# Turning each round's attention peaks with four 32x32 transposes on VectorE instead of a matmul through PSUM

## Chip, cores and metric

The kernel runs on all 8 cores of one Trainium2 chip, as one launch. Its time is the device time, in microseconds (us), of the slowest core.

## What is computed

A transformer layer on an input `x` of 4 x 2048 tokens with 256 channels: layer norm, then 16-head attention with a clipped relative position bias, and beside it a feed-forward part with weights reduced to signs and one scale per row. Both are added to `x`:

```python
xn = layernorm(x)
energy = einsum('bhqd,bhkd->bhqk', q, k) + bias[rel]      # 16 heads of 16 channels
att = softmax(energy / (sqrt(256) * temp), axis=-1)
attention = einsum('bhqk,bhkd->bhqd', att, v) @ Wp + bp
ffn = gelu(xn @ binarize(w1).T + b1) @ binarize(w2).T + b2
return x + attention + ffn
```

The change concerns the softmax: the largest energy of each query (its peak) is taken off before the exponential.

## The kernel before, in words

Two cores share a batch. Each has 1024 queries and all 2048 keys, and works through 32 rounds: 16 heads times two chunks of 512 queries. A round h has these parts, and every engine takes its own part of them from one common list (`ORDER`, lines 88 to 122, one letter per step), in the order of that list:

- **m**, 16 maxima. TensorE (`max_unit`, line 593) multiplies 128 queries by 512 keys into one PSUM bank. VectorE (`reduce_unit`, line 1033) reduces the bank to one maximum per query: line 1048, or line 1045 where the bias varies and is added on the way.
- **k**, the peak. VectorE (`take_peak`, line 1050) reduces the 16 maxima of each query row to its peaks, four columns of 128 queries. GpSimd (`split_peak`, line 1261) scales them by -1/2^15 and splits them into a high and a low float16 part with three small operations (lines 1267 to 1269), into `peak_parts`, 128 x 8.
- **T**, the turn. TensorE (`turn_peak`, line 665) multiplies `peak_parts` with an identity matrix, so that the 128 x 8 values become 8 rows of 128 in a PSUM bank. VectorE (`take_turned`, line 1055) casts them to `peak_rows` in SBUF (line 1060). SyncE (`load_peak`, line 456) waits for that cast and issues two DMAs (line 463), which put the rows beside the queries in `q_stack`.
- **X**, 8 pairs of score tiles. TensorE (`scores`, line 617) multiplies keys by queries, now with the rows of the peaks, so the peak is already off. ScalarE takes the exponential (line 834). The first X of a round waits for the two DMAs of its peaks.
- **P**, four value products (`times_v`, line 640, matmuls of line 651), then **a**, **d** and **S**, which copy, split and sum what they gave. VectorE divides (lines 1070 and 1072).

Between these stand the steps of the feed-forward part and of later heads' projections. The rounds overlap in the list: maxima of round h + 1 stand among the exponentials of round h.

The letters m, T, S and O (and J, in the last projection) share three PSUM banks in turn. `schedule()` (line 182) gives each such step its place in the rotation, and the letters that do so are those of `IN_SLOT` (line 179). Before TensorE fills a place it waits until VectorE is done with the step three places earlier (`max_slot`, line 588):

```python
def max_slot(place):
    at_least(pe, unit_done, place - 2)
    return MAX_BANKS[place % 3]
```

So TensorE is at most three of these steps ahead of VectorE. `peak_parts` and `peak_rows` have two halves, used by even and odd rounds.

Of the kernel before, what the change touches and what calls it, by code (L numbers as in the profile page):

```python
# [15 lines left out]
F16 = mybir.dt.float16  # L16
# [3 lines left out]
P = 128  # L20
# [10 lines left out]
TPC = CHUNK // P  # L31
# [35 lines left out]
MAX_BANKS = (0, 1, 2)  # L67
RING_BANKS = (3, 5)
PAIR = 2
ATT_BANK = 7  # L70
X_BANKS = (0, 2, 3, 3)
PREP_BANKS = (7, 5, 6)
FREE_BANK = 4
SPLIT_ORDER = "kqv"
# [101 lines left out]
    "O": [("o_turn", 0, 0), ("o_turn", 1, 0), ("o_turn", 0, 1)],  # L176
    "J": [("project", 0, j, k) for j in range(2) for k in range(KT)],
}
IN_SLOT, IN_RING = "mTSO", "XlAHy"


def schedule():
# [23 lines left out]
STEPS = schedule()  # L206

EXP_DONE = {t: a[0] + 1 for k, a in STEPS if k == "exp" for t in a[1]}
TURNED = {a[1]: a[0] + 1 for k, a in STEPS if k == "turn"}
ALPHA_DONE = [a[0] + 1 for k, a in STEPS if k == "alpha"][0]  # L210
MAX_DONE = {a[1]: a[0] + 1 for k, a in STEPS if k == "max"}
HID_DONE = {(a[1], a[2]): a[0] + 1 for k, a in STEPS if k == "hidden"}
# [11 lines left out]
def at_least(engine, sem, value):  # L224

    if value > 0:
        engine.wait_ge(sem, value)


def build(nc, x, wq, bq, wk, bk, wv, bv, wp, bp, tab, temperature, w1t, b1, w2t, b2, out):  # L230
    with ExitStack() as ctx:
        def sb(name, shape, dt=F32):
            return ctx.enter_context(nc.sbuf_tensor(name, shape, dt))

        def sem(name):
            return ctx.enter_context(nc.semaphore(name))
# [6 lines left out]
        ident16 = sb("ident16", [P, P], F16)  # L243
# [33 lines left out]
        peaks = sb("peaks", [P, 2, TPC, CHUNKS])  # L277
        peak = sb("peak", [P, 2, TPC])
        peak_rest = sb("peak_rest", [P, 2, TPC])
        peak_parts = sb("peak_parts", [P, 2, 2, TPC], F16)  # L280
        peak_rows = sb("peak_rows", [2 * TPC, 2, P], F16)
        rden = sb("rden", [P, 2, TPC])


# [47 lines left out]
        ps = ctx.enter_context(nc.psum_tensor("ps", [P, 8, CHUNK], F32))  # L332
# [22 lines left out]
        bias_loaded = [sem(f"bias_loaded{s}") for s in range(2)]  # L355
        bias16_loaded = [sem(f"bias16_loaded{s}") for s in range(2)]
        unit_ready, unit_done = sem("unit_ready"), sem("unit_done")
        peak_ok, peak_split = sem("peak_ok"), sem("peak_split")
        peak_loaded = [sem(f"peak_loaded{s}") for s in range(2)]
        ring_ready, ring_taken = sem("ring_ready"), sem("ring_taken")  # L360
        pv_done, att_copied, att_split = sem("pv_done"), sem("att_copied"), sem("att_split")
# [23 lines left out]
        def _(sp):  # L385
# [70 lines left out]
            def load_peak(h):  # L456

                n, c = head_round(h)
                sp.wait_ge(unit_done, TURNED[h])
                for half in range(2):  # L460
                    rows = slice(HALF * half + SROWS, HALF * half + MROWS)
                    dst = q_stack[rows, n % SLOTS, c * CHUNK:(c + 1) * CHUNK].rearrange("a (t p) -> a t p", p=P)
                    sp.dma_start(dst, peak_rows[:, h % 2, :]).then_inc(peak_loaded[h % 2], 16)

# [19 lines left out]
            for kind, args in STEPS:  # L486
                if kind == "load_first":
                    load_first(*args)
                elif kind == "load_w1":
                    load_w1(*args)  # L490
                elif kind == "load_w2":
                    load_w2(*args)
                elif kind == "store_bias":
                    store_bias(*args)
                elif kind == "store_bias16":
                    store_bias16(*args)
                elif kind == "load_rows":
                    load_all_rows()
                elif kind == "stack":
                    load_stack(*args)  # L500
                elif kind == "bias":
                    load_bias(*args)
                elif kind == "bias16":
                    load_bias16(*args)
                elif kind == "turn":
                    load_peak(args[1])

            for c in range(QCHUNKS):
                for j in range(2):
# [6 lines left out]
        def _(pe):  # L516
            def turn_x(i, t):
# [6 lines left out]
                if i < 2:  # L524
                    pe.matmul(ps[:, X_BANKS[i], t * P:(t + 1) * P], ident[:, :], ident[:, :], start=True, stop=True)
                pe.wait_ge(xn_ok, TPC * i + t + 1)
# [61 lines left out]
# [4 lines that stand above are left out]
# [70 lines left out]
                                         fold16[:, :], start=part == 0, stop=part == 1)  # L662
                last.then_inc(unit_ready, 1)

            def turn_peak(place, h):
                bank = max_slot(place)
                pe.wait_ge(peak_split, h + 1)
                pe.matmul(ps[0:2 * TPC, bank, 0:P], peak_parts[:, h % 2].rearrange("p a t -> p (a t)"), ident16[:, :],
                          start=True, stop=True).then_inc(unit_ready, 1)

            def late_qk(place, i, part):

                what, c = LATE[i]
# [70 lines left out]
            for kind, args in STEPS:  # L744
                if kind == "turn_bias":
                    turn_bias(*args)
                elif kind == "turn_x":
                    turn_x(*args)
                elif kind == "spread_bound":
                    spread_bound(*args)  # L750
                elif kind == "early_qk":
                    early_qk(*args)
                elif kind == "max":
                    max_unit(*args)
                elif kind == "exp":
                    scores(*args)
                elif kind == "pv":
                    times_v(*args)
                elif kind == "sum":
                    sum_att(*args)  # L760
                elif kind == "turn":
                    turn_peak(*args)
                elif kind == "v":
                    values(*args)
                elif kind == "late":
                    late_qk(*args)
                elif kind == "alpha":
                    alphas(*args)
                elif kind == "hidden":
                    hidden(*args)  # L770
                elif kind == "y":
                    ffn_out(*args)
                elif kind == "o_turn":
                    turn_o(*args)
                elif kind == "project":
                    project_o(*args)
# [138 lines left out]
        def _(dve):  # L915
# [136 lines left out]
                at_least(dve, peak_split, h - 1)  # L1052
                dve.tensor_reduce(peak[:, h % 2, :], peaks[:, h % 2], AX.X, ALU.max).then_inc(peak_ok, 1)  # L1053

            def take_turned(place, h):

                dve.wait_ge(unit_ready, place + 1)
                if h >= 2:
                    dve.wait_ge(peak_loaded[h % 2], 16 * 2 * (h // 2))
                dve.tensor_copy(peak_rows[:, h % 2, :],  # L1060
                                ps[0:2 * TPC, MAX_BANKS[place % 3], 0:P]).then_inc(unit_done, 1)

            def divide(place, h):

# [54 lines left out]
            for kind, args in STEPS:  # L1119
                if kind == "largest_small":  # L1120
                    largest_small(*args)
                elif kind == "largest":
                    largest(*args)
                elif kind == "inverse":
                    inverse(*args)
                elif kind == "factors":
                    factors(*args)
                elif kind == "largest_v":
                    largest_v(*args)
                elif kind == "value_factors":  # L1130
                    value_factors(*args)
                elif kind == "moments":
                    moments_of(*args)
                elif kind == "weigh":
                    weigh(*args)
                elif kind == "x_low":
                    take_low(*args)
                elif kind == "split_w":
                    split_w(*args)
                elif kind == "part_of":  # L1140
                    part_of(*args)
                elif kind == "max":
                    reduce_unit(*args)
                elif kind == "peak":
                    take_peak(*args)
                elif kind == "turn":
                    take_turned(*args)
                elif kind == "att_split" and args[0] == ROUNDS - 1:
                    split_last_att()
                elif kind == "sum":  # L1150
                    divide(*args)
                elif kind == "scales":
                    hidden_scales()
                elif kind == "o_turn":
                    take_o(*args)
                elif kind == "project" and args[-1] == KT - 1:
                    take_projected(*args[:-1])

        @block.gpsimd
        def _(pool):  # L1160
# [12 lines left out]

            pool.memset(all_ones[:, :], 1.0)
            pool.memset(zero_col[:, :], 0.0)
            for m in (ident, ident16, flip16):
                pool.memset(m[:, :], 0.0)
            pool.memset(bias32[:, :, VARIED:TAB], 0.0)
# [22 lines left out]
            near, rest = bias32[:, :, 0:VARIED], tab_in  # L1201
# [59 lines left out]
            def split_peak(h):  # L1261

                pool.wait_ge(peak_ok, h + 1)
                if h >= 2:
                    pool.wait_ge(unit_done, TURNED[h - 2])
                rest, parts = peak_rest[:, h % 2, :], peak_parts[:, h % 2]
                link(pool.tensor_scalar(rest, peak[:, h % 2, :], -1.0 / ONE, None, ALU.mult))  # L1267
                link(pool.tensor_copy(parts[:, 0, :], rest))
                pool.tensor_tensor(parts[:, 1, :], rest, parts[:, 0, :], ALU.subtract).then_inc(peak_split, 1)
# [96 lines left out]
```

## Time and profile before

| | us |
|---|---|
| median of 3 runs (lowest to highest) | 430.64 (430.62 to 430.70) |
| the profiled execution's own time | 426.75 |
| its span, on core 5, the slowest | 425.0 |
| spans of the eight cores | 418.3 to 425.0 |

The profile is that of core 5. Times in the trace count from the start of its span; the 1.75 us between span and time lie around it. Engines are named PE (TensorE matmuls), PEld (TensorE weight loads, which start as soon as the waits ahead of a matmul are over), DVE (VectorE), ACT (ScalarE), POOL (GpSimd) and SPq (SyncE's queue of DMA issues). An L with a number is a line of the kernel. A row with x4 stands for four instructions of one kind, and its time runs from the first one's start to the last one's end. What stands in brackets is the idle time of the engine just before, and what ended it. The ends of matmuls are modelled, and so PE can be shown as busy while TensorE in fact waits.

### The profile page before, as it was taken

How to read it: one execution, taken by the hardware profiler on the slowest of the kernel's cores; microseconds unless marked ns; L12 is line 12 of the kernel's file. 1: busy time of each engine (PE TensorE's matmuls, PEld its weight loads, DVE VectorE, ACT ScalarE, POOL GpSimd, SP SyncE). 2: the span in 40 equal slices, each digit the busy share in tenths (PEclk: the TensorE clock that was granted, in tenths of full speed). 3: DMA queues.
4: the chain of work that ended last, by engine and by line, in shares of the span. 5: the costliest groups of instructions: out<-in, count | busy, mean ns of one | idle time of the engine just before them, and what ended most of it. 6: DMA issues, size and time to landing. Idle time of an engine off the chain costs nothing.

```text
span 425.0 us, 8472 instructions; the slowest of 8 cores (418.3 to 425.0 us)
## 1 busy us (share of the span) xinstructions
PE 406.0 (96%) x2983; PEld 144.3 (34%) x2983; DVE 377.2 (89%) x813; ACT 354.7 (83%) x390; POOL 196.6 (46%) x259
## 2 busy tenths in 40 slices
PE   6679989999999999999999999999999999999996
PEld 6544623242232322232333333232322323432334
DVE  4987989977999999999999999999999999989423
ACT  1787677876999999999887989999999998789970
POOL 8374008432734862836220267576642650267220
PEclk9899989997999999999999999999999999999999
DMA  6522441274031211260304210424060212300002
GB/s 186 188 80 48 127 121 64 40 137 111 2 96 32 38 62 39 47 166 4 63 1 125 66 34 5 89 63 126 2 171 17 55 35 39 88 1 2 3 1 100
DMA packets 26371, 28.41 MB, mean 67 GB/s; under 512 B 5092, under 2 KB 19048, under 8 KB 26328
## 3 DMA queue, kind: packets, MB, share of 16 engines
q1 hardware_dynamic: 26328, 27.86, 26.1%
q8 instruction: 24, 0.39, 0.4%
q14 instruction: 19, 0.16, 0.1%
HBM read 20.23 MB, written 1.20 MB: 50 GB/s over the span
## 4 chain that ended last, share of the span: by engine, by line
PE 79%; DVE 8%; ACT 6%; issue 3%; DMA 2%; POOL 1%; SPq 0%; ACTq 0%; POOLq 0%; DVEq 0%
PE ps L651 27%; PE ps L606 19%; PE ps L627 14%; ACT exps L834 4%; PE ps L635 3%; PE ps L557 3%; PE ps L715 2%; PE ps L736 2%; PE ps L661 2%; PE ps L716 2%; PE ps L699 2%; DVE peaks L1048 1%; DVE stats L928 1%; PE ps L700 1%; DMA q_stack<-q_part 1%
## 5 line engine op out<-in xcount | busy, mean ns | idle before, releaser
L1048 DVE TENSOR_REDUCE peaks<-ps 128x1 f32<-128x512 f32 x448 | 282.1, 683 | 12.2 <-PE ps L606 9.1
L834 ACT ACTIVATE exps<-ps,exp_scale 128x1024 f32<-128x1024 f32 x256 | 268.7, 1115 | 17.6 <-PE ps L627 12.6
L651 PE MATMUL ps<-exps,v_ones 128*32 128x512 f32 x1024 | 138.1, 611 | 0.3 <-ACT exps L834 0.2
L606 PE MATMUL ps<-k_stack,q_stack 48*128 48x512 f16 x512 | 133.9, 388 | 1.0 <-DVE peaks L1048 0.4
L627 PE MATMUL ps<-q_stack,k_stack 50*128 50x512 f16 x512 | 110.1, 386 | 2.1 <-ACT exps L834 1.4
L606 PEld LDWEIGHTS ps<-k_stack,q_stack 48*128 48x128 f16 x512 | 37.0, 93 | 112.0 <-DVE peaks L1048 77.3
L1267 POOL TENSOR_SCALAR peak_rest<-peak 128x4 f32<-128x4 f32 x32 | 7.0, 220 | 123.8 <-DVE peak L1053 113.9
L1171 POOL TENSOR_TENSOR early<-early,zero_col 128x512 f16<-128x512 f32 x31 | 32.2, 1038 | 39.4 <-ACT early L844 22.1
L1045 DVE CUSTOM_DVE_ANT_0 ps<-ps,bias_max 128x512 f32<-128x512 f32 x64 | 42.9, 712 | 1.4 <-PE ps L606 0.8
L627 PEld LDWEIGHTS ps<-q_stack,k_stack 50*128 50x128 f16 x512 | 26.1, 94 | 42.7 <-ACT exps L834 32.8
L1240 POOL TENSOR_TENSOR early<-early 128x512 f16<-128x512 f32 x31 | 35.9, 1158 | 2.4
L651 PEld LDWEIGHTS ps<-exps,v_ones 128*32 128x32 f32 x1024 | 20.4, 108 | 40.6 <-issue 35.8
L844 ACT ACTIVATE early<-ps 128x512 f32<-128x512 f32 (+1 forms) x32 | 19.2, 598 | 1.7 <-PE ps L651 1.2
L1277 POOL TENSOR_TENSOR early<-early,hid_inverse 128x512 f32<-128x512 f32 x16 | 16.6, 1038 | 6.1 <-ACT qk_val L884 6.1
L1281 POOL TENSOR_TENSOR hid_parts<-early,hid_parts 128x512 f16<-128x512 f32 x16 | 18.5, 1158 | 0.7
L1171 POOL TENSOR_TENSOR hid_parts<-early,zero_col 128x512 f16<-128x512 f32 x16 | 16.6, 1039 | 0.7
L635 PE MATMUL ps<-bias_exp,flip 128*128 128x128 f16 (+1 forms) x128 | 16.8, 255 | 0.0
L715 PE MATMUL ps<-sign,hid_parts 128*128 128x256 bf16 x64 | 15.0, 275 | 0.0
L716 PE MATMUL ps<-sign,hid_parts 128*128 128x256 bf16 x64 | 14.8, 272 | 0.0
L1221 POOL TENSOR_TENSOR k_part<-qk_val,k_part 128x512 f16<-128x512 f32 x8 | 9.7, 1208 | 10.8 <-ACT k_part L805 5.5
L875 ACT ACTIVATE early<-ps,b_col,gelu_scale 128x512 f32<-128x512 f32 x16 | 11.6, 773 | 2.7 <-PE ps L700 2.5
L661 PEld LDWEIGHTS ps<-fold,early 128*128 128x128 f16 x256 | 9.3, 96 | 12.9 <-DVE peaks L1048 8.3
(151 smaller groups left out, 404.5 us busy)
## 6 DMA issues: line engine op xcount, KB each, us to landing
bias_max<-bias_dram SPq DMA_DIRECT2D x16, 640.0 KB, 4.3
bias_exp<-bias_dram SPq DMA_DIRECT2D x16, 256.0 KB, 3.8
x_in<-in_x SPq DMA_DIRECT2D x4, 512.0 KB, 8.5
q_stack<-q_part SPq DMA_DIRECT2D x30, 64.0 KB, 2.4
k_stack<-k_part SPq DMA_DIRECT2D x30, 64.0 KB, 2.3
k_stack<-k_part SPq DMA_DIRECT2D x34, 32.0 KB, 2.0
q_stack<-q_part SPq DMA_DIRECT2D x34, 32.0 KB, 2.2
hid_parts<-in_w1t SPq DMA_DIRECT2D x1, 1024.0 KB, 11.1
```

The costliest lines, as they stand in the source:

```text
L606: pe.matmul(ps[:, max_slot(place), :], q_stack[rows, n % SLOTS, queries], k_stack[rows, n % SLOTS, pair * CHUNK:(pair + 1) * CHUNK], start ...
L627: last = pe.matmul(ps[:, bank + half, :], k_stack[rows, n % SLOTS, i * P:(i + 1) * P], q_stack[rows, n % SLOTS, c * CHUNK:(c + 1) * CHUNK] ...
L635: last = pe.matmul(ps[:, bank + half, 0:width], flip16[:, :], bias_exp[:, n % 2, 2 * half + part, 2 * P - width:2 * P], start=False, stop= ...
L651: last = pe.matmul(ps[g * VCOLS:(g + 1) * VCOLS, ATT_BANK, :], v_ones[:, key_tile, n, :], exps[:, tile % RING, :], start=quad == 0, stop=q ...
L715: pe.matmul(dst, hid_high[:, m, cols], sign2[:, m, :], start=m == 0, stop=False)
L716: last = pe.matmul(dst, hid_low[:, m, cols], sign2[:, m, :], start=False, stop=m == HT - 1)
L834: act.activation(exps[:, at:at + len(tiles), :], ps[:, bank:bank + len(tiles), :], ACT.Exp, scale=exp_scale[:, 0:1]).then_inc(ring_taken, 1)
L844: act.activation(to, ps[:, ATT_BANK, :], ACT.Copy).then_inc(att_copied, 1)
L1045: dve.tensor_tensor_reduce(out=src, in0=src, in1=near, scale=1.0, scalar=-3.0e38, op0=ALU.add, op1=ALU.max, accum_out=into).then_inc(unit_ ...
L1048: dve.tensor_reduce(into, src, AX.X, ALU.max).then_inc(unit_done, 1)
L1171: return pool.tensor_tensor(to, what, zero_col[:, 0:1].to_broadcast([P, what.shape[1]]), ALU.add)
L1240: pool.tensor_tensor(att_parts[:, 1, :], att, att_parts[:, 0, :], ALU.subtract).then_inc(att_split, 1)
```

## The change

The turn no longer uses TensorE or PSUM. GpSimd writes the two parts into the first 8 of 32 columns of `peak_parts` (the others are set to zero once, at the start). VectorE transposes four blocks of 32 x 32, each from another 32 partitions, into the 32 rows of `peak_rows`, of which the DMAs take the first 8. VectorE itself now waits for GpSimd's split, SyncE and GpSimd wait for the new semaphore `turned_ok`, and T leaves the rotation of the three banks. The list of steps is the same.

```diff
+BLOCK = 32
...
-IN_SLOT, IN_RING = "mTSO", "XlAHy"
+IN_SLOT, IN_RING = "mSO", "XlAHy"
...
-TURNED = {a[1]: a[0] + 1 for k, a in STEPS if k == "turn"}
...
-        peak_parts = sb("peak_parts", [P, 2, 2, TPC], F16)
-        peak_rows = sb("peak_rows", [2 * TPC, 2, P], F16)
+        peak_parts = sb("peak_parts", [P, 2, BLOCK], F16)
+        peak_rows = sb("peak_rows", [BLOCK, 2, P], F16)
...
 def load_peak(h):
...
-                sp.wait_ge(unit_done, TURNED[h])
+                sp.wait_ge(turned_ok, h + 1)
...
-                    sp.dma_start(dst, peak_rows[:, h % 2, :]).then_inc(peak_loaded[h % 2], 16)
+                    sp.dma_start(dst, peak_rows[0:2 * TPC, h % 2, :]).then_inc(peak_loaded[h % 2], 16)
...
-            def turn_peak(place, h):
-                bank = max_slot(place)
-                pe.wait_ge(peak_split, h + 1)
-                pe.matmul(ps[0:2 * TPC, bank, 0:P], peak_parts[:, h % 2].rearrange("p a t -> p (a t)"), ident16[:, :],
-                          start=True, stop=True).then_inc(unit_ready, 1)
...
-            def take_turned(place, h):
-                dve.wait_ge(unit_ready, place + 1)
+            def turn_peak(h):
+                dve.wait_ge(peak_split, h + 1)
                 if h >= 2:
                     dve.wait_ge(peak_loaded[h % 2], 16 * 2 * (h // 2))
-                dve.tensor_copy(peak_rows[:, h % 2, :],
-                                ps[0:2 * TPC, MAX_BANKS[place % 3], 0:P]).then_inc(unit_done, 1)
+                for at in range(0, P, BLOCK):
+                    last = dve.transpose(peak_rows[:, h % 2, at:at + BLOCK], peak_parts[at:at + BLOCK, h % 2, :])
+                last.then_inc(turned_ok, 1)
...
+            pool.memset(peak_parts[:], 0.0)
...
 def split_peak(h):
...
-                if h >= 2:
-                    pool.wait_ge(unit_done, TURNED[h - 2])
-                rest, parts = peak_rest[:, h % 2, :], peak_parts[:, h % 2]
+                at_least(pool, turned_ok, h - 1)
+                rest = peak_rest[:, h % 2, :]
+                parts = peak_parts[:, h % 2, 0:2 * TPC].rearrange("p (a t) -> p a t", a=2)
```

## Rows read from the trace of the kernel before

**Rows 1.** Engines over the whole span: busy time, share, instructions (page, part 1).
```profile
PE 406.0 (96%) x2983; PEld 144.3 (34%) x2983; DVE 377.2 (89%) x813; ACT 354.7 (83%) x390; POOL 196.6 (46%) x259
```
**Rows 2.** Busy time by stretch, instructions in brackets, then clock, DMA share, GB/s.
```profile
45.00:108.00 63.00, 60.98 (x374) 20.78 (x372) 55.43 (x114) 46.94 (x54) 23.98 (x31) 0.92 0.39 87
108.00:340.00 232.00, 230.79 (x1789) 69.79 (x1788) 226.40 (x472) 217.17 (x226) 118.28 (x160) 1.00 0.24 60
340.00:398.00 58.00, 58.00 (x483) 19.18 (x482) 53.27 (x107) 50.92 (x56) 24.58 (x34) 1.00 0.13 30
```
**Rows 3.** Waits from 108 to 390 us: us in total, times, longest.
```profile
PEld ps L606 <- DVE peaks L1048: 61.4, 117, 0.8
...
DVE peaks L1048 <- PE ps L606: 4.0, 14, 0.7
DVE ps L1045 <- PE ps L606: 0.5, 2, 0.3
DVE peak_rows L1060 <- PE ps L668: 0.2, 1, 0.2
```
**Rows 4.** Tile of the turned peaks: duration min/median/max in ns, first and last start.
```profile
L1060 DVE CAST peak_rows<-ps x32: 269/269/280, 50.1 to 398.4; 8x128 f16<-8x128 f32 x32
L668 PE MATMUL ps<-ident,peak_parts x32: 216/219/267, 49.9 to 398.1; 128*8 128x128 f16 x32
```
**Rows 5.** VectorE in order of time around two turns (start us, us).
```profile
325.34 0.27 DVE L1060 CAST peak_rows<-ps 8x128 f16<-8x128 f32 x1
325.54 1.89 DVE L1048 TENSOR_REDUCE peaks<-ps 128x1 f32<-128x512 f32 x3
...
190.93 0.28 DVE L1060 CAST peak_rows<-ps 8x128 f16<-8x128 f32 x1
191.44 0.69 DVE L1048 TENSOR_REDUCE peaks<-ps 128x1 f32<-128x512 f32 x1 [0.23 <-PE ps L606]
```
**Rows 6.** Small VectorE operations: the timeline at 24 us, then two groups.
```profile
24.29 0.15 DVE L1020 TENSOR_SCALAR v_inverse<-v_power 128x1 int32<-128x1 int32 x1
24.48 0.15 DVE L1022 TENSOR_SCALAR v_power<-v_power 128x1 f32<-128x1 f32 x1
24.55 0.14 DVE L1023 TENSOR_SCALAR v_inverse<-v_inverse 128x1 f32<-128x1 f32 x1
26.04 0.38 DVE L931 BATCH_NORM_AGGREGATE moments<-stats 128x2 f32<-128x6 f32 x4
...
L928 DVE BATCH_NORM_STATS2 stats<-x_in 128x6 f32<-128x256 f32 x16 | 5.6, 412 | 4.4 <-DMA x_in<-in_x 4.4
L931 DVE BATCH_NORM_AGGREGATE moments<-stats 128x2 f32<-128x6 f32 x16 | 1.5, 157 | 0.1
```
**Rows 7.** Weight loads on TensorE after two value products, at 322 and 324 us.
```profile
322.11 0.16 PEld L651 LDWEIGHTS ps<-exps,v_ones 128*32 128x32 f32 x8 [0.40 <-issue]
323.11 0.10 PEld L606 LDWEIGHTS ps<-k_stack,q_stack 48*128 48x128 f16 x2 [0.84 <-DVE peaks L1048]
...
323.86 0.16 PEld L651 LDWEIGHTS ps<-exps,v_ones 128*32 128x32 f32 x8 [0.26 <-issue]
324.89 0.10 PEld L627 LDWEIGHTS ps<-q_stack,k_stack 50*128 50x128 f16 x2 [0.49 <-issue]
```
**Rows 8.** Round 9, about 153 us: GpSimd splits the peaks, VectorE takes them.
```profile
153.24 0.20 POOL L1269 TENSOR_TENSOR peak_parts<-peak_rest,peak_parts 128x4 f16<-128x4 f32 x1
153.84 0.28 DVE L1060 CAST peak_rows<-ps 8x128 f16<-8x128 f32 x1
```
**Rows 9.** Last round, about 398 us: split, cast and the first scores behind them.
```profile
397.62 0.20 POOL L1269 TENSOR_TENSOR peak_parts<-peak_rest,peak_parts 128x4 f16<-128x4 f32 x1
...
398.40 0.28 DVE L1060 CAST peak_rows<-ps 8x128 f16<-8x128 f32 x1 [0.59 <-PE ps L668]
...
401.52 0.10 PEld L627 LDWEIGHTS ps<-q_stack,k_stack 50*128 50x128 f16 x2 [0.17 <-ACT exps L834]
```
**Rows 10.** GpSimd, the group of the memset nearest in size to the added one.
```profile
L1180 POOL MEMSET fold<- 128x32 f16 x1 | 0.1, 114 | 0.0
```

More of the change, by code:

```diff
@@ L357, in build @@
         unit_ready, unit_done = sem("unit_ready"), sem("unit_done")
-        peak_ok, peak_split = sem("peak_ok"), sem("peak_split")
+        peak_ok, peak_split, turned_ok = sem("peak_ok"), sem("peak_split"), sem("turned_ok")
         peak_loaded = [sem(f"peak_loaded{s}") for s in range(2)]
@@ L505, in _ @@
                 elif kind == "turn":
-                    load_peak(args[1])
+                    load_peak(*args)
             for c in range(QCHUNKS):
@@ L760, in _ @@
                     sum_att(*args)
-                elif kind == "turn":
-                    turn_peak(*args)
                 elif kind == "v":
@@ L1146, in _ @@
                 elif kind == "turn":
-                    take_turned(*args)
+                    turn_peak(*args)
                 elif kind == "att_split" and args[0] == ROUNDS - 1:
```

## The prediction, made before the changed kernel ran

> **What bounds the kernel now.** I read the engines' totals first. TensorE is shown as busy for 406.0 us of a span of 425.0 and VectorE for 377.2 [rows 1], so at first sight TensorE is the limit. But matmul ends are modelled, and the waits say who is late. The table by stretch shows where to look: from 108 to 340 us VectorE is busy for 226.40 of 232.00 us, 97.6%, and from 340 to 398 for 53.27 of 58.00, 92%; before that, from 45 to 108, for 55.43 of 63.00 [rows 2]. From 108 to 390 us TensorE's weight loads for new maxima waited 61.4 us, in 117 waits, until VectorE's reduces (L1048) had freed a bank, while VectorE waited for TensorE 4.0 + 0.5 + 0.2 = 4.7 us in all [rows 3]. So TensorE is held back by VectorE, and in these 282 us nearly every microsecond added to VectorE must show. After 398 us VectorE has only the last divisions and projections.
>
> **What the change removes.** The cast L1060 ran 32 times, 269 ns at the median, from 50.1 to 398.4 us [rows 4]. What it costs VectorE is the distance to the next start, since ends and starts overlap: 325.34 to 325.54, 0.20 us, where the next bank was ready; 190.93 to 191.44 where it wasn't [rows 5]. I take 0.20 and leave the rest to the waits. On TensorE goes a matmul of 219 ns [rows 4], but it hardly takes any of the engine's time: after a value product the next weight load starts 1.00 us later without a turn (322.11 to 323.11) and 1.03 us later with one between (323.86 to 324.89) [rows 7]. I cost it at nothing, as TensorE waits for VectorE anyway. The PSUM place also goes: TensorE can then have one more maximum ready across each turn, worth something only to the 4.7 us of VectorE's waits. The 14 of them that ended with a maximum average 4.0 / 14 = 0.29 us [rows 3], less than one reduce, so one place more, and a slower VectorE, should close most of them. I take 3 us back, with 0 and 4.7 as ends.
>
> **What it adds on VectorE.** Four transposes of 32 columns a turn. No row shows a transpose; the nearest are small operations from SBUF to SBUF. With 6 columns one lasts 157 ns and with 256 columns 412 ns [rows 6], 1.02 ns a column, so 32 columns make 157 + 26 x 1.02 = 184 ns from start to end. From start to start it depends on whether they overlap. Four of 6 columns with no wait between took 0.38 us, so they started (0.38 - 0.157) / 3 = 0.074 us apart, and with one column 24.48 to 24.55, 0.07 [rows 6]; 26 columns more make it 0.10. Where each waited for the one before it was 24.29 to 24.48, 0.19, for a duration of 0.15 [rows 6], which for 184 ns makes 0.22. So one transpose costs between 0.10 and 0.22 us; 0.07, the spacing of the smallest operations, is the floor. I take 0.20, near the upper end, because a transpose can hand out its first column only when its last one has come in, and because each reads other partitions than the one before, which no operation in the trace does. Three at 0.20, and the last at 0.10 as a reduce from PSUM follows it, make 0.70 us a turn: 0.50 more than the cast.
>
> The Trainium skill has a rule that speaks against this change. The rows show small operations starting 0.07 us apart, but these all start at the same partition. "VectorE: DVE Perf Modes", section "Two Vector instructions with no wait between them", says that an instruction whose input starts in another quadrant (32 partitions) than the last read from that memory is held until all earlier ones have finished. By the rows' 0.10 a turn would grow by 0.20 us, 5.8 us in all; with that hold by 3 x 0.184 + 0.10 - 0.20 = 0.45 us, 13 us in all. No row of this kernel shows a hold.
>
> **How many turns count.** Of the 32 casts, 26 lie between 108 and 390 us and all count. Of the five before, I count three, since VectorE has idle time there (7.57 of 63 us [rows 2]). The last, at 398.40, doesn't: it stood idle for 0.59 us for TensorE's matmul, while GpSimd's split was over at 397.82 [rows 9]. The transposes can start then and are done at about 398.6, no later than the cast (398.68), and the scores that need them start at 401.52, released by ScalarE [rows 9]. That makes 29.
>
> **What moves.** VectorE now waits for GpSimd's split itself. In round 9, the tightest of the 32, the split ended at 153.44 and the cast began at 153.84 [rows 8]; 0.4 us of cover, so nothing, and where GpSimd was late TensorE, and VectorE behind it, had to wait for it as well. If that cover went, the reduces queued behind the turn would wait, and TensorE for their banks. SyncE issues the same two DMAs in the same place, up to 0.5 us later after the split; behind them stand loads for later heads. The first scores need the rows several maxima later, except in the last round (above). GpSimd's wait for the turn two rounds before is long met. Its memset of 128 x 64 float16 at the start is near one of 128 x 32, 114 ns [rows 10], beside VectorE's and the DMAs' first work: nothing.
>
> **Sum.** 29 x 0.50 = 14.5, less 3, is 11.5 us. On the profiled execution's own 426.75 us that makes 438.2; the median of the runs is 430.64 / 426.75 = 1.009 times as long, so 442 us. Ends of the likeliest case: 3 x 0.184 + 0.10 with 4.7 back, 13 - 4.7 = 8 us, 439; four at 0.22 and nothing back, 29 x 0.68 = 20 us, 451.
>
> **Rivals.** *The transposes overlap.* For it: all small operations with no wait between do [rows 6]. Against it: none of those changes partitions or turns data. A turn grows by 0.20, 5.8 us, less 3: 429.5, times 1.009 is 433.5 us.
>
> *The freed place and matmul win (faster).* At each T TensorE no longer stands before the bank and the split, so the next maximum is ready sooner, VectorE's 4.7 us of waits all go, and the transposes follow each other at 0.07: 4 x 0.07 - 0.20 = 0.08, times 29 is 2.3 us. 426.75 - 2.4 = 424.4, times 1.009 is 428.2 us. It decides from below (0.20 + 4.7 / 29) / 4 = 0.09 us a transpose. For it: waits such as the 0.23 us right behind the cast at 190.93 [rows 5]. Against it: they are few.
>
> *VectorE isn't the bound.* If TensorE's 96% [rows 1] were real, the extra VectorE time would vanish in bank waits: 430.6 us. Against it stand 61.4 us of waits against 4.7 [rows 3]; for it only the stretch from 340 us, at 92%.
>
> **Chances and range.** Serial, as forecast: 0.60. Overlapping: 0.25. Freed place: 0.08. Not the bound: 0.07. A difference under about 0.2%, 0.9 us, can't be told from no change here. The first two cases are slower but for a little of the second, which with the third makes faster 0.09; same 0.07; slower 0.84. The range goes from 432, the slower part of the overlapping case, to 448, most of the serial one, and leaves out the last two cases and the serial case's top.
>
> **What would show it.** Right: four transposes a turn about 0.2 us apart, VectorE busy for some 13 us more, its share from 108 us on at 98% or more, its waits for TensorE shorter, no wait ahead of the first transpose. The overlapping case would show starts 0.1 us apart. Wrong altogether would be: VectorE waiting for GpSimd at the turns, its idle time growing, transposes much over 0.22 us, or the first scores of a round waiting for the DMAs of the peaks.

## The result and the profile after

The changed kernel takes 439.50 us (median of 4 runs, 438.60 to 440.23) against 430.67 us of the kernel before, by these medians 1.0205 times as long. The ratio on record is 1.0263, 95% interval 1.0210 to 1.0316; it would belong to 428.2 us for the kernel before, whose four runs here (430.62 to 430.90) lie above its median on each of the other chips used (427.5 to 429.3), and a repeat on another chip, below, gives 1.0257. Ratios leave out the few slow runs, in most of which the cores of one die had a granted clock of about 0.8 and the time was some 10% longer; medians include them. The changed kernel's profiled execution took 440.13 us, with a span of 438.3 us on core 4.

First the engines over the whole span (page, part 1), to be read beside [rows 1]:

```profile
PE 412.7 (94%) x2951; PEld 141.3 (32%) x2951; DVE 390.8 (89%) x909; ACT 355.8 (81%) x390; POOL 196.6 (45%) x260
```

VectorE is busy for 390.8 us where it was 377.2, 13.6 us more, with 96 more instructions: 128 transposes for 32 casts. TensorE has 32 matmuls less. By stretch, as in [rows 2]:

```profile
108.00:340.00 232.00, 227.03 (x1690) 65.26 (x1690) 226.99 (x514) 210.32 (x219) 114.08 (x150) 1.00 0.23 60
340.00:408.00 68.00, 67.60 (x545) 20.95 (x544) 64.20 (x146) 58.76 (x63) 31.24 (x40) 1.00 0.15 34
```

VectorE stands at 226.99 of 232 us, 97.8%, and at 94.4% in the last stretch, which was 92%. TensorE got through 1690 matmuls from 108 to 340 us where it was 1789, as it must if the whole list moves at VectorE's pace. The waits from 108 to 400 us, again up to shortly before the last round, which answer to [rows 3]; first TensorE's weight loads, then, from the same view for VectorE, all that it waited for:

```profile
PEld ps L606 <- DVE peaks L1040: 72.1, 138, 0.8
...
DVE peaks L1040 <- PE ps L606: 2.8, 10, 0.7
DVE ps L1037 <- PE ps L606: 0.7, 3, 0.3
```

TensorE now waits 72.1 us for banks, 61.4 before; VectorE's own waits fell from 4.7 to 3.5 us, and no wait for GpSimd at the turns is among them.

The transposes in the view of their tile (minimum, median and maximum in ns), which answers to [rows 4]:

```profile
L1053 DVE STREAM_TRANSPOSE peak_rows<-peak_parts x128: 187/199/204, 51.6 to 411.8; 32x32 f16<-32x32 f16 x128
```

And in order of time, three turns with what follows each, which answers to [rows 5]:

```profile
286.03 0.83 DVE L1053 STREAM_TRANSPOSE peak_rows<-peak_parts 32x32 f16<-32x32 f16 x4
286.79 0.13 DVE L1063 RECIPROCAL rden<-ps 128x4 f32<-128x4 f32 x1
...
295.08 0.83 DVE L1053 STREAM_TRANSPOSE peak_rows<-peak_parts 32x32 f16<-32x32 f16 x4
295.85 3.03 DVE L1040 TENSOR_REDUCE peaks<-ps 128x1 f32<-128x512 f32 x5
...
314.83 0.83 DVE L1053 STREAM_TRANSPOSE peak_rows<-peak_parts 32x32 f16<-32x32 f16 x4
315.69 0.17 DVE L1045 TENSOR_REDUCE peak<-peaks 128x4 f32<-128x16 f32 x1
```

Four take 0.83 us at 199 ns each, so they start (0.83 - 0.199) / 3 = 0.21 us apart: none overlaps the next. From the first transpose to the next reduce of a PSUM bank it is 0.77 us (295.08 to 295.85), where the cast took 0.20. If the next operation reads SBUF, as L1045 does, it starts only after the last transpose has ended, 0.86 us on.

Round 9 and the last round, which answer to [rows 8, 9]:

```profile
158.73 0.20 POOL L1263 TENSOR_TENSOR peak_parts<-peak_rest,peak_parts 128x4 f16<-128x4 f32 x1
159.20 0.83 DVE L1053 STREAM_TRANSPOSE peak_rows<-peak_parts 32x32 f16<-32x32 f16 x4
...
410.93 0.20 POOL L1263 TENSOR_TENSOR peak_parts<-peak_rest,peak_parts 128x4 f16<-128x4 f32 x1
411.16 0.84 DVE L1053 STREAM_TRANSPOSE peak_rows<-peak_parts 32x32 f16<-32x32 f16 x4
...
414.82 0.10 PEld L627 LDWEIGHTS ps<-q_stack,k_stack 50*128 50x128 f16 x2 [0.17 <-ACT exps L826]
```

In round 9 the split ends at 158.93, still 0.27 us ahead of the transposes. In the last round the transposes start 0.03 us after the split, and the scores that need them start at 414.82, again released by ScalarE.

### The profile page after: what moved, and what is told of

It reads as the page before. It is cut to its first block, busy times and chain, and to the rows that moved or that the text cites. A ratio compares the mean times of both kernels' runs of the same rounds, so it can differ in the third digit from the quotient of the medians.

```text
span 438.3 us, 8473 instructions; the slowest of 8 cores (432.8 to 438.3 us)
## 1 busy us (share of the span) xinstructions
PE 412.7 (94%) x2951; PEld 141.3 (32%) x2951; DVE 390.8 (89%) x909; ACT 355.8 (81%) x390; POOL 196.6 (45%) x260
## 4 chain that ended last, share of the span: by engine, by line
PE 56%; DVE 25%; issue 7%; ACT 5%; POOL 4%; DMA 2%; SPq 1%; ACTq 0%; DVEq 0%; POOLq 0%
PE ps L651 18%; DVE peaks L1040 14%; PE ps L606 14%; PE ps L627 8%; ACT exps L826 3%; PE ps L557 3%; DVE peak_rows L1053 3%; PE ps L635 2%; PE ps L730 2%; PE ps L709 1%; PE ps L693 1%; PE ps L583 1%; PE ps L710 1%; DMA q_stack<-q_part 1%; PE ps L661 1%
## 5 line engine op out<-in xcount | busy, mean ns | idle before, releaser
L1040 DVE TENSOR_REDUCE peaks<-ps 128x1 f32<-128x512 f32 x448 | 280.3, 679 | 10.9 <-PE ps L606 8.7
L606 PE MATMUL ps<-k_stack,q_stack 48*128 48x512 f16 x512 | 139.7, 387 | 6.9 <-DVE peaks L1040 1.9
L627 PE MATMUL ps<-q_stack,k_stack 50*128 50x512 f16 x512 | 112.4, 384 | 2.4 <-ACT exps L826 1.7
L1053 DVE STREAM_TRANSPOSE peak_rows<-peak_parts 32x32 f16<-32x32 f16 x128 | 25.3, 198 | 1.3
```

The costliest lines, as they stand in the source:

```text
L606: pe.matmul(ps[:, max_slot(place), :], q_stack[rows, n % SLOTS, queries], k_stack[rows, n % SLOTS, pair * CHUNK:(pair + 1) * CHUNK], start ...
L627: last = pe.matmul(ps[:, bank + half, :], k_stack[rows, n % SLOTS, i * P:(i + 1) * P], q_stack[rows, n % SLOTS, c * CHUNK:(c + 1) * CHUNK] ...
L1040: dve.tensor_reduce(into, src, AX.X, ALU.max).then_inc(unit_done, 1)
L1053: last = dve.transpose(peak_rows[:, h % 2, at:at + BLOCK], peak_parts[at:at + BLOCK, h % 2, :])
```

## The experiments

Chips differ a little (the kernel before took 427.5 to 430.7 us on those used), so each kernel is compared with the runs of the kernel before on its own chip. Three theories were to be told apart. A: VectorE's own time is the whole matter, and it is long because each transpose starts at other partitions than the one before and is held for that. B: a transpose is serial in itself. C: the loss comes from the moved wait or the new rotation, not from the transposes. Beside the times I use one length from the trace, from the first to the last peak (start of the small reduce `peak<-peaks`, 32 a core), as the median of the eight cores: 346.2 us in the kernel before, 359.0 in the changed one. TensorE's granted clock bears on that length. On most cores it is for some microseconds between 45 and 110 us at the lower of its two levels (1.2 of 2.4 GHz), and cores with more of it are longer: in the kernel before, the four cores with a mean clock of 1.00 in that stretch take 344.4 to 346.4 us, the two with 0.92 take 348.8 and 349.0. Where it matters, cores of the same mean clock there are compared.

**The same partitions four times**

```diff
-    last = dve.transpose(peak_rows[:, h % 2, at:at + BLOCK], peak_parts[at:at + BLOCK, h % 2, :])
+    last = dve.transpose(peak_rows[:, h % 2, at:at + BLOCK], peak_parts[0:BLOCK, h % 2, :])
```

> All four transposes of a turn read partitions 0 to 31; the peaks of the other 96 partitions are replaced by those (another shift in the exponential). Theory A, each transpose is held because it starts at another partition than the one before: starts now 0.10 to 0.13 us apart instead of 0.21, the next reduce about 0.45 us after the first transpose instead of 0.77; 29 turns x 0.32 us less, so 429 to 433 us against 439.5 of the changed kernel. Theory B, a transpose is serial in itself: starts stay 0.21 us apart and the time 438 to 441 us. Theory C, the time was lost to the moved wait or to the list and not to the transposes: 437 to 441 us whatever the spacing.

Measured: 428.70 us, 0.9994 times the kernel before (0.9963 to 1.0026); for the 430.67 us of the first chip that ratio means 430.4. A turn of it in order of time on VectorE:

```profile
199.47 0.47 DVE L1053 STREAM_TRANSPOSE peak_rows<-peak_parts 32x32 f16<-32x32 f16 x4
199.87 1.83 DVE L1040 TENSOR_REDUCE peaks<-ps 128x1 f32<-128x512 f32 x3
```

The median transpose lasts 157 ns here, and starts are (0.47 - 0.157) / 3 = 0.10 us apart; the next reduce starts after 0.40 us instead of 0.77. Nothing but the partitions read has changed, and the whole loss is gone. B and C fall. The rule on instructions whose input starts in another quadrant, of the Trainium skill ("VectorE: DVE Perf Modes", section "Two Vector instructions with no wait between them"), which the prediction weighed, agrees with these traces: 0.21 us where the quadrant changes, 0.10 where it doesn't; and, as it also says, an operation behind them that reads SBUF in another quadrant is held (0.86 us) while one that reads PSUM isn't (0.77 us).

**Each block twice**

```diff
+        peak_spare = sb("peak_spare", [BLOCK, 2, P], F16)
...
+    dve.transpose(peak_spare[:, h % 2, at:at + BLOCK], peak_parts[at:at + BLOCK, h % 2, :])
     last = dve.transpose(peak_rows[:, h % 2, at:at + BLOCK], peak_parts[at:at + BLOCK, h % 2, :])
...
```

> Each block is transposed twice, the first result into a tile that nothing reads, so four more instructions a turn, each at the same partitions as the one behind it. Theory A: within a pair starts 0.10 to 0.13 us apart, between pairs 0.21; four more a turn cost 0.4 to 0.5 us, 29 turns 12 to 15 us: 451 to 455 us. Theory B: all 0.21 apart, 0.84 us a turn, 24 us: 463 to 465 us. Theory C, VectorE's time isn't what counts: under 445 us.

Measured: 451.27 us, 1.0524 times (1.0477 to 1.0572). The first half of a turn, in order of time on VectorE:

```profile
200.62 0.19 DVE L1054 STREAM_TRANSPOSE peak_spare<-peak_parts 32x32 f16<-32x32 f16 x1
200.75 0.16 DVE L1055 STREAM_TRANSPOSE peak_rows<-peak_parts 32x32 f16<-32x32 f16 x1
200.92 0.20 DVE L1054 STREAM_TRANSPOSE peak_spare<-peak_parts 32x32 f16<-32x32 f16 x1
201.05 0.16 DVE L1055 STREAM_TRANSPOSE peak_rows<-peak_parts 32x32 f16<-32x32 f16 x1
...
201.76 1.83 DVE L1041 TENSOR_REDUCE peaks<-ps 128x1 f32<-128x512 f32 x3
```

Within a pair, on the same partitions, the second starts 0.13 us after the first, before that has ended; the first of the next pair starts 0.17 us on, when the one ahead is over. A turn is 1.14 us long (200.62 to 201.76), 0.37 more than the changed kernel's. 29 turns make 10.7 us, and the time grew by 1.0524 - 1.0263 = 2.6%, 11 us; the length from first to last peak grew by 10.3 us (359.0 to 369.3). So VectorE's microseconds at the turns come through about one for one here.

**The matmul and its place kept**: the kernel before, with the cast exchanged, for which `peak_parts` and `peak_rows` are laid out as in the changed kernel.

```diff
...
-                dve.tensor_copy(peak_rows[:, h % 2, :],
-                                ps[0:2 * TPC, MAX_BANKS[place % 3], 0:P]).then_inc(unit_done, 1)
+                dve.wait_ge(peak_split, h + 1)
+                for at in range(0, P, BLOCK):
+                    last = dve.transpose(peak_rows[:, h % 2, at:at + BLOCK], peak_parts[at:at + BLOCK, h % 2, :])
+                last.then_inc(unit_done, 1)
...
```

> The kernel before, with the cast replaced by the four transposes and nothing else: TensorE's matmul and its PSUM place stay (nothing reads what the matmul writes), and so do the waits. Theory A: VectorE's added 0.57 us a turn is the whole loss, so this is as slow as the changed kernel or 1 to 3 us slower, 439 to 443 us; the freed place and matmul are worth that little. Rival D: freeing the place and the matmul won much, and the transposes cost even more: 444 us or more. Rival C, the moved wait and the new rotation cost: under 437 us.

Measured: 444.44 us, 1.0367 times (1.0313 to 1.0421), and on another chip, with the expectation

> The kernel with the matmul kept, unaltered, as the yardstick for the one with one column on the same chip: 1.031 to 1.042 times the kernel before, as first measured.

444.21 us, 1.0353 times (1.0279 to 1.0426). The changed kernel once more, on a third chip, with the expectation

> The changed kernel, unaltered, beside the three below on one chip. 1.021 to 1.032 times the kernel before, as first measured. It is the yardstick for what the place and the matmul are worth: the kernel with the matmul kept (first measured at 1.037) should stand about 1% above it.

440.23 us, 1.0257 times (1.0204 to 1.0310). So the freed place and matmul win about 1.0%, 4 us, though the intervals overlap a little and the runs with and without the matmul aren't known to share a chip; the length from first to last peak says 362.6 and 364.9 against 359.0 and 359.1 us, 4 to 6. That is more than the 1 to 3 I expected of A; by its time the kernel stands at the edge of rival D, in which freeing them won much. The same difference without the hold, again with the matmul kept:

```diff
-    last = dve.transpose(peak_rows[:, h % 2, at:at + BLOCK], peak_parts[at:at + BLOCK, h % 2, :])
+    last = dve.transpose(peak_rows[:, h % 2, at:at + BLOCK], peak_parts[0:BLOCK, h % 2, :])
```

> As the kernel with the matmul kept, but all four transposes read partitions 0 to 31 (the peaks of the other 96 partitions are replaced by those), so they start 0.10 us apart. It differs from the first experiment only in that TensorE's matmul and its PSUM place are still there. If freeing them is worth 3 to 5 us, as the difference of the matmul-kept kernel and the changed one says, this one is 1.007 to 1.013 times the kernel before, where the first experiment was 0.999. If that difference was chance, it is 0.998 to 1.003 as well.

434.72 us, 1.0144 times (1.0090 to 1.0197), a little above the expected range, against 0.9994 without matmul and place; the lengths are 349.7 and 347.4 us. By time that is 1.5%, by length 2.3 us. Four comparisons thus put it between 2 and 6 us.

Part of that spread is the clock. These are the stretches from 45 to 110 us (columns as in [rows 2]) of core 5 in the kernel with the matmul kept and in the changed one, then of core 1 in the same two with all transposes on the same partitions:

```profile
45.00:110.00 65.00, 62.25 (x382) 21.59 (x382) 59.35 (x133) 49.53 (x56) 26.73 (x34) 0.95 0.33 81
45.00:110.00 65.00, 61.55 (x382) 21.24 (x380) 59.41 (x134) 48.83 (x56) 25.51 (x33) 0.95 0.32 83
...
45.00:110.00 65.00, 63.03 (x396) 21.97 (x395) 60.30 (x139) 52.20 (x59) 29.78 (x39) 0.97 0.31 81
45.00:110.00 65.00, 62.58 (x393) 21.27 (x391) 60.24 (x139) 52.13 (x59) 29.78 (x39) 0.97 0.32 81
```

At 0.95 the length is 362.3 us with the matmul kept (two cores) and 358.3 to 360.3, median 359.0, without (thirteen cores of both traces of the changed kernel). At 0.97, on the same partitions, it is 349.5 to 349.7 (six cores) against 346.8 to 346.9 (four). So at the same clock the place and the matmul are worth some 3 us. The larger figures hold cores with a lower clock: 0.89 to 0.92 on all eight in the second trace of the matmul kept, 0.87 on the slowest core of the kernel with matmul and same partitions, which takes 432.2 us where the other seven take 423.4 to 427.0. Whether the matmul brings this lower clock about isn't shown.

**One column**: is it the place or the matmul? The edit is to the kernel with the matmul kept.

```diff
-                pe.matmul(ps[0:2 * TPC, bank, 0:P], peak_parts[:, h % 2, 0:2 * TPC], ident16[:, :],
+                pe.matmul(ps[0:2 * TPC, bank, 0:1], peak_parts[:, h % 2, 0:2 * TPC], ident16[:, 0:1],
```

> The kernel with the matmul kept, but that matmul has one column instead of 128, so TensorE's time for it nearly goes while the PSUM place and both waits of TensorE at T stay (nothing reads what it writes). If the place and its waits are what the change won back, it is as the kernel with the full matmul, 1.033 to 1.040 times the kernel before, and the stretch from first to last turn about 362 us; if the matmul's own 0.22 us counted, it is as the changed kernel, 1.022 to 1.030, and about 359 us.

444.21 us, 1.0368 times (1.0296 to 1.0440), and a length of 364.6 us, as with the full matmul on the same chip (444.21 and 364.9). But the matmul shrank less than I expected; the view of the tile `peak_parts`:

```profile
L669 PE MATMUL ps<-ident,peak_parts x32: 163/167/167, 51.6 to 416.1; 128*8 128x1 f16 x32
```

167 ns against 219, and the ends of matmuls are modelled. From its start to that of the next matmul, which isn't modelled, it is 116 ns against 152 (medians over the turns of all cores), so only a quarter was taken away. This points to the place and its waits, but doesn't settle it.

**One transpose of 128 x 32.** One instruction turns all four blocks without a change of partitions, but leaves each block's rows in its own 32 partitions, so the DMAs are cut in four. (The last round keeps the four transposes.)

```diff
...
+                    last = dve.transpose(peak_rows[:, h % 2, :], peak_parts[:, h % 2, :])
...
+                        for q in range(4):
+                            sp.dma_start(to[:, :, q, :], peak_rows[BLOCK * q:BLOCK * q + 2 * TPC, h % 2, :]).then_inc(
+                                peak_loaded[h % 2], 16)
```

> One transpose of 128 x 32 a turn (each group of 32 partitions keeps its own rows), and eight DMAs of 32 columns where there were two of 128; the last round stays as in the changed kernel. Theory A: VectorE spends 0.14 us a turn, less than the cast's 0.20, TensorE and PSUM stay free: 426 to 430 us, faster than the kernel before (430.7). Rival E: the six more DMA issues of 0.6 us a turn hold SyncE's queue, and the first scores of a round or a head's loads come late: 432 us or more, with waits of TensorE for DMAs of the peaks. Theory C: about 439 us.

Measured: 444.88 us, 1.0368 times (1.0310 to 1.0426). The rival E came true. SyncE's queue in order of time; the turn before 202 us was over at 199.3:

```profile
201.56 0.58 SPq L394 DMA_DIRECT2D k_stack<-k_part  x1
202.18 14.66 SPq L470 DMA_DIRECT2D q_stack<-peak_rows  x16
216.94 0.63 SPq L393 DMA_DIRECT2D q_stack<-q_part  x1
```

Two turns' 16 issues of 0.6 us stand between a head's loads, and wait behind them. The waits for DMAs over the whole span show both effects; first what TensorE's scores waited for, then its maxima:

```profile
PE ps L635 <- DMA q_stack<-peak_rows: 9.5, 5, 2.7
PEld ps L614 <- DMA k_stack<-k_part: 3.8, 2, 2.5
PE ps L614 <- DMA k_stack<-k_part: 3.2, 2, 2.4
PEld ps L614 <- DMA q_stack<-q_part: 1.7, 1, 1.7
```

What VectorE gained, SyncE's queue lost several times over.

**One transpose, half the DMAs.** To cut the issues, only the high part of the peaks is used, written twice, so that one DMA serves both halves of the stack. (The low part of the peaks is left out.)

```diff
-                link(pool.tensor_scalar(rest, peak[:, h % 2, :], -1.0 / ONE, None, ALU.mult))
-                link(pool.tensor_copy(parts[:, 0, :], rest))
-                pool.tensor_tensor(parts[:, 1, :], rest, parts[:, 0, :], ALU.subtract).then_inc(peak_split, 1)
+                pool.tensor_scalar(parts, peak[:, h % 2, None, :].to_broadcast([P, 2, TPC]), -1.0 / ONE, None,
+                                   ALU.mult).then_inc(peak_split, 1)
...
+                dst = q_stack[SROWS:P:HALF, n % SLOTS, c * CHUNK:(c + 1) * CHUNK].rearrange("a (t p) -> a t p", p=P)
...
+                    for at in range(0, P, BLOCK):
+                        sp.dma_start(dst[:, :, at:at + BLOCK], peak_rows[at:at + 2 * TPC, h % 2, :]).then_inc(
+                            peak_loaded[h % 2], 16)
```

> One transpose of 128 x 32 a turn, and only the high float16 part of the peaks (the low part is left out: the exponential's shift is then rounded, the same for all keys of a query), written twice by one GpSimd operation, so that one DMA serves both halves of the stack: four DMAs of 32 columns a turn instead of eight. Last round: four transposes and one DMA. VectorE spends 0.13 us a turn instead of the cast's 0.20, the place and the matmul are gone: 0.985 to 0.993 times the kernel before. Rival: SyncE's queue still makes the first scores late, with two more issues of 0.6 us a turn than before: 1.00 or more.

Measured: 426.45 us, 0.9931 times (0.9895 to 0.9966): 0.7% faster than the kernel before, at the very end of the range expected, and so faster than both kernels. A turn on VectorE in order of time, 0.13 us from start to start:

```profile
233.09 0.20 DVE L1057 STREAM_TRANSPOSE peak_rows<-peak_parts 128x32 f16<-128x32 f16 x1
233.22 3.38 DVE L1044 TENSOR_REDUCE peaks<-ps 128x1 f32<-128x512 f32 x5
```

No wait for the DMAs of the peaks is left. The control, the kernel before with the high part alone and one DMA a turn:

> The kernel before (matmul, PSUM place and cast) with only the high part of the peaks, written twice, and one DMA a turn: the control for the kernel with one transpose and the high part. VectorE's and TensorE's work is the same and VectorE bounds the kernel: 0.995 to 1.001. Rival: GpSimd's three operations or the DMAs were on the path: under 0.99.

429.76 us, 1.0018 times (0.9980 to 1.0055). So the gain is that of the one transpose with its freed place, not of the lighter split and DMAs. Against this control it is 0.9% by time, nearly 4 us, and 2.3 us by length (344.6 against 346.8); 0.07 us less a turn, 2 us, and some 3 us for the place would be 5, and what takes the rest isn't shown.

## Why the prediction was right

- **The bound.** VectorE was the limit: its extra time came through about one for one with the doubled blocks, and went with the hold. One sign was missed: its share was to be 98% or more from 108 us on, and was 97.8% up to 340 us and 94.4% after.
- **The transposes.** Starts 0.20 us apart forecast, 0.21 measured. The last one costs 0.14 us before a reduce, where I took 0.10. A turn is 0.77 us, not 0.70, and the term is 29 x 0.57 = 16.5 us, not 14.5. The reason I gave for the upper end, that a transpose can hand out nothing before its last column is in, is not the one: on the same partitions they overlap. The partitions alone decide, the second half of my reason.
- **What comes back.** I took 3 us for the freed place, out of 0 to 4.7; the runs say 2 to 6, and some 3 at the same clock. Not all of it shows as waits that end, which was my reason: VectorE's fell by only 1.2 us. How the rest comes back isn't shown.
- **Cover and tail.** No wait ahead of the transposes, the last round no later: as forecast.
- **The size.** 11.5 us were forecast on the profiled execution, and its own time grew by 440.13 - 426.75 = 13.4, which the turns' term, 2 us too small, would account for. On cores with the same mean clock from 45 to 110 us the length from first to last peak grew by 11 to 13 us (with the repeat's trace, at 0.92 from 348.8 and 349.0 to 361.0 and 361.7, at 0.97 from 346.0 and 347.5 to 358.6). The median grew by 8.8 instead, and by 440.23 - 429.33 = 10.9 on the chip of the repeat. The step that failed here is the last: multiplying by 430.64 / 426.75 supposed that the 3.9 us between that profiled execution and the median would be there afterwards too, and the changed kernel's profiled execution lies 0.6 us above its median. The two misses partly cancel, 442 against 439.5, so how near the total came is in part luck.
- **The rivals.** Overlapping transposes would have given 433.5; the experiment that made them overlap gave the time of the kernel before. The freed place pays for part of the difference: with the place kept too, the length at a clock of 0.97 is 349.6 us against 346.0 and 347.5 before, 2 to 4 us more and not the 5.8 of that rival. Why so little of VectorE's added time shows there is open.

## What to carry to other kernels

An operation's length isn't its price: price it by the distance to the next start, and ask whether the next one may start early. Several small VectorE operations on different groups of partitions cost nearly double of what the same ones on one group did here (0.77 us a turn against 0.40); look for one instruction over all partitions, and then count the DMA issues that its layout asks for, since a queue with 0.6 us an issue can lose more than VectorE gains. A resource freed off the path (here a PSUM place and the matmul that filled it) can still be worth some microseconds where two engines hand work to and fro.

## What was not expected of the hardware

A one-column matmul with 128 rows still lasts 167 ns in the trace, with ends that are modelled, 219 with 128 columns. And in the kernel before, the slowest core, 5, had a lower clock than core 0 just before 108 us; the table of stretches shows core 5 first, then core 0 (columns as in [rows 2]):

```profile
96.00:108.00 12.00, 11.75 (x66) 2.92 (x65) 9.09 (x21) 8.36 (x10) 4.49 (x3) 0.76 0.44 99
```

```profile
96.00:108.00 12.00, 11.68 (x80) 3.43 (x79) 11.55 (x28) 11.02 (x13) 7.20 (x6) 1.00 0.37 100
```

Core 5 ran this stretch at a mean granted clock of 0.76, so partly at the lower of the two levels (1.2 of 2.4 GHz), and VectorE, which waited 2.6 us there for TensorE's maxima and on core 0 not at all, was busy for 9.09 us where it was 11.55 on core 0. Core 5's length from first to last peak is 349.0 us against core 0's 344.4. In the changed kernel's slowest core, 4, the same stretch is at 1.00, but its clock was low earlier: from 45 to 110 us the mean is 0.92, as on core 5 before, and 0.95 on its other seven cores. What sets off the drop wasn't tried.
